# Semaphores by consumer for the second layer's loads, square roots on ScalarE, and ternary groups rounded by GpSimd alone, in a two-layer attention and feed-forward kernel

## The chip, the cores and the metric

The kernel runs as one launch on the eight cores of one Trainium2 chip. Each core computes four of the 32 sequences, and nothing is exchanged between cores. On a core five engines run at once and meet in semaphores: TensorE (PE in the profile, its weight loads PEld), VectorE (DVE), ScalarE (ACT), GpSimd (POOL) and SyncE (SP, which only issues DMAs here). The metric is the device time in microseconds (us) of the slowest core. Times of this kernel are the median of three runs.

## The reference

`x` is (32, 64, 256) in f32, `ctx_2048` the same shape. Four residual blocks follow each other, each on a layer-normed `x`. The first feed-forward and the group weights of the second are where the change works:

```python
def _act_quant(x):                                   # L0 feed-forward: one level per row
    scale = 127.0 / jnp.clip(jnp.max(jnp.abs(x), axis=-1, keepdims=True), 0.0001, None)
    return jnp.clip(jnp.round(x * scale), -128, 127) / scale
def _linear_bit(x, w, g):                            # _rmsnorm: g * x * rsqrt(mean(x*x) + 1e-8)
    return _act_quant(_rmsnorm(x, g)) @ _ternary_quant(w).T
h = silu(_linear_bit(x, w1, g1)) * _linear_bit(x, w2, g2);  y = _linear_bit(h, w3, g3)

w_g = w.astype(bf16).reshape(-1, 64)                 # L1 feed-forward: ternary groups of 64
scale = jnp.clip(jnp.mean(jnp.abs(w_g), axis=-1, keepdims=True), 1e-08, None)
q = jnp.clip(jnp.round(w_g / scale), -1, 1)
w_hat = (q * scale).reshape(w.shape);  w + (w_hat - w)           # all in bf16

x = x + L0_xattn(layernorm(x), ctx)      # 16 heads of 16 over 2048 keys, 8-bit fake quantization
x = x + L0_ffn(layernorm(x))             # 256 -> 1024 -> 256, ternary weights
x = x + L1_xattn(layernorm(x), ctx, itok)  # latent keys, rope, a mask of 9 keys
x = x + L1_ffn(layernorm(x))             # gate and up 256 -> 2 x 1024, down 1024 -> 256
```

## The kernel before, in words

A core holds its 256 rows of `x` as two tiles of 128 rows (t = 0, 1). The program has five stages, each a block in which every engine has its own list of instructions; a block ends when all engines have ended theirs, and the next begins then. Inside a block only semaphores order the engines, and an engine takes its own list strictly in order.

1. **Start** and **keys and values** (`l0_keys_values`): loads, projections and quantization for the first attention, and the ternary cut of the first feed-forward's weights.
2. **First attention** (`l0_attention`): 32 rounds n (16 heads by 2 row tiles). PE scores a round in two halves (L938), VectorE scales each half from PSUM and takes its minimum (L992), ScalarE takes the exponential to 8 bits (L1021), PE turns the result (L948), VectorE or ScalarE move it (L912, L914), GpSimd spreads it to bf16 (L1060), PE weighs the values (L962). At this block's start SyncE issues eight small loads for the second layer's attention (L750) and then five large ones (L761, L763); all eight small ones count one semaphore, `loaded`. In round 3 PE also computes the latent keys (`compress`, L782), and waits there for all eight. At its end GpSimd has made the mask (`mask`) and PE the rope keys (`spread`).
3. **First projection and feed-forward** (`l0_project_ffn`): PE turns the attention's rows (L1297) and projects them (L1302). VectorE adds the residual, measures the rows, multiplies by the two gains (L1209) and takes the largest of each row (L1213). The reciprocal root of the mean square is made by VectorE (`rsqrt`, L110 to L115: a first guess by integer arithmetic and three Newton steps, each instruction waiting for the one before). Then the rows are rounded to int8 and copied to bf16 (L1226, L1227), turned by PE (L1314), moved by ScalarE (L1151), multiplied by the gate and up weights (L1327), passed through Silu (L1157) and gated by VectorE (L1234). A second root of the same kind follows for the hidden rows (from L1239 to L1244), then a second rounding (`h16`, L1247 to L1250), turning (L1350), the down projection (L1355), and the query projection of the second layer (L1371 to L1271). Beside it PE and ScalarE fold weights of the second layer (`fold_queries`, `move_queries`, L826 and L832; `fold_values`, `move_folded`, L842 and L848), and short rows of matmuls without use keep PE busy (`keep_warm`, L863).
4. **Group weights**: six chunks `g_w` of 128 x 1024 bf16 (chunks 0 to 3 gate and up, 4 and 5 down). VectorE sums and scales them (L628 to L638). Per chunk GpSimd multiplies by the reciprocal (L646), rounds to int8 (L647); ScalarE takes the sign (`signs`, L653); GpSimd multiplies by the scale and makes the detour over the difference (L661, L662, L663). PE turns a chunk (`turn_groups`, L672), ScalarE moves it to its place (`move_groups`, L680, L683). Chunks 0 to 3 are made in stage 3, 4 and 5 in stage 5.
5. **Second attention and feed-forward** (`l1_attention_ffn`): queries by PE (L1636, L1640), rope by VectorE (L1509), scores in four batches b, masked by VectorE (L1515), their largest subtracted (b = 0 and 3 by VectorE at L1521, 1 and 2 by GpSimd at L1620), exponential (L1451), division (GpSimd at L1627, the last batch VectorE at L1532), values, output projection (L1672); then gate and up in four pieces (L1691), turning of the hidden rows (L1701) and the down projection (L1708), which needs chunks 4 and 5.

## Time and profile before

| | |
|---|---|
| runs | 305.74, 308.67, 308.02 us, median 308.02 |
| profiled execution | span 310.7 us on core 3, the slowest; the others 297.3 to 305.4 (no time beyond the span is recorded for it) |
| first attention, core 3 | 74.9 to 188.4 |
| projection and first feed-forward | 188.7 to 253.3 |
| second attention and feed-forward | 253.6 to 310.7 |
| VectorE, whole span | 248.0 us busy of 310.7 |

The page gives busy time by engine and the idle time ahead of each group of instructions with what ended it. The timeline rows quoted below have the start, the length and the engine of one instruction or of several alike, and in brackets how long the engine stood idle before it and which engine's work ended that.

### The profile page before, as it was taken

The page shows a single profiled execution, that of the slowest core. Times are in us where ns is not written, and L with a number is a line of the kernel's source. Part 1 is how long each engine was busy: PE and PEld are TensorE (multiplying, and loading weights), DVE is VectorE, ACT ScalarE, POOL GpSimd, SP SyncE. Part 2 cuts the span into 40 slices and gives each one's busy share as a digit, 9 for nine tenths or more (in the row PEclk, how much of TensorE's full clock was granted, in tenths as well). Part 3 has the DMA queues.
Part 4 walks back from the last instruction along what each step waited for, and adds up shares of the span by engine and source line. Part 5 has one row for each costly group of instructions (what it writes and reads, how often), then busy time and mean ns, then how long its engine had stood idle before and what let it go on. Part 6 is the DMA issues. An engine that isn't in the chain of part 4 may idle for free. (4 is left out here: it accounts for less than half of the span.)

```text
span 310.7 us, 4939 instructions; the slowest of 8 cores (297.3 to 310.7 us)
## 1 busy us (share of the span) xinstructions
PE 216.6 (70%) x1903; PEld 146.0 (47%) x1903; DVE 248.0 (80%) x465; ACT 168.6 (54%) x196; POOL 162.3 (52%) x105
## 2 busy tenths in 40 slices
PE   0675989857507878787877698921710889979996
PEld 0552665554104554444544465700200668957565
DVE  0469989996903999999999968899799885693785
ACT  1106729777722999999999953401730334355510
POOL 6004845532121678688897666995097039475000
PEclk9999988876655677868888855885765799999999
DMA  5999300001999600000000003000000000000001
GB/s 108 116 284 319 70 1 0 2 0 10 156 239 265 217 17 2 2 0 2 2 0 2 3 1 103 0 0 0 0 0 0 3 0 2 2 2 0 0 2 35
DMA packets 9975, 15.29 MB, mean 49 GB/s; under 512 B 1472, under 2 KB 7424, under 8 KB 9728
## 3 DMA queue, kind: packets, MB, share of 16 engines
q1 hardware_dynamic: 7616, 13.41, 17.0%
q0 software_dynamic: 2336, 1.57, 3.8%
q8 instruction: 15, 0.25, 0.3%
q14 instruction: 8, 0.07, 0.1%
HBM read 16.29 MB, written 0.26 MB: 53 GB/s over the span
## 5 line engine op out<-in xcount | busy, mean ns | idle before, releaser
L992 DVE TENSOR_SCALAR_CACHE_REDUCE neg_scores<-ps_s,neg_q_step 128x1024 f32<-128x1024 f32 x64 | 80.3, 1278 | 15.9 <-PE ps_s L938 15.4
L1060 POOL TENSOR_SCALAR probsT<-words 128x2048 bf16<-128x2048 uint8 x31 | 58.7, 1897 | 36.0 <-ACT words L914 24.7
L1021 ACT ACTIVATE probs<-neg_scores,exp_bias 128x2048 uint8<-128x2048 f32 x32 | 63.8, 1996 | 3.2 <-DVE exp_bias L997 3.2
L938 PE MATMUL ps_s<-kT,qT 128*128 128x512 bf16 x128 | 47.9, 469 | 3.1 <-DVE neg_scores L992 2.0
L948 PE MATMUL ps_w<-ident,probs 128*128 128x128 bf16 x244 | 23.7, 255 | 16.7 <-DVE words L912 12.5
L948 PEld LDWEIGHTS ps_w<-ident,probs 128*128 128x128 bf16 x244 | 19.3, 115 | 31.3 <-issue 28.6
L914 ACT ACTIVATE words<-ps_w 128x1024 uint16<-128x1024 uint16 x20 | 20.4, 1018 | 16.6 <-PE ps_w L948 16.6
L327 PE MATMUL ps_k<-w_qkv,condT 128*128 128x256 f32 x64 | 17.0, 426 | 12.1 <-DMA condT<-in_condT 9.6
L495 POOL TENSOR_TENSOR rest<-kf,parts 128x1024 f32<-128x1024 f32 x4 | 8.5, 2128 | 29.0 <-ACT parts L421 29.0
L962 PEld LDWEIGHTS ps_o<-v_int,probsT 128*128 128x128 bf16 x512 | 18.2, 100 | 11.5 <-issue 8.0
L646 POOL TENSOR_TENSOR g_hat<-g_w,g_inv 128x1024 bf16<-128x1024 bf16 x6 | 11.4, 1901 | 19.0 <-POOLq L1136 14.2
L327 PEld LDWEIGHTS ps_k<-w_qkv,condT 128*128 128x128 f32 x64 | 13.4, 216 | 15.3 <-issue 11.9
L962 PE MATMUL ps_o<-v_int,probsT 128*128 128x16 bf16 x512 | 18.1, 171 | 1.8 <-POOL probsT L1060 1.1
L354 PE MATMUL ps_v<-condT,w_qkv 128*128 128x512 f32 x32 | 16.6, 669 | 2.5 <-DVE q L517 1.8
L661 POOL TENSOR_TENSOR g_hat<-g_hat,g_scale 128x1024 bf16<-128x1024 bf16 x6 | 11.4, 1900 | 12.1 <-ACT g_hat L653 12.0
L662 POOL TENSOR_TENSOR g_hat<-g_hat,g_w 128x1024 bf16<-128x1024 bf16 x6 | 13.9, 2319 | 0.5
L938 PEld LDWEIGHTS ps_s<-kT,qT 128*128 128x128 bf16 x128 | 10.4, 108 | 7.2 <-DVE neg_scores L992 4.3
L374 PE MATMUL ps_t<-ident,parts 128*128 128x128 bf16 x128 | 10.0, 247 | 5.3 <-DVE kT L553 2.6
L663 POOL TENSOR_TENSOR g_w<-g_w,g_hat 128x1024 bf16<-128x1024 bf16 x6 | 13.0, 2175 | 0.5
L497 POOL TENSOR_TENSOR parts<-rest,parts 128x1024 bf16<-128x1024 f32 x4 | 9.7, 2424 | 5.8 <-ACT parts L425 5.8
L374 PEld LDWEIGHTS ps_t<-ident,parts 128*128 128x128 bf16 x128 | 9.1, 112 | 6.9 <-issue 4.9
L140 DVE BATCH_NORM_STATS2 stats_ln<-x 128x6 f32<-128x256 f32 x8 | 3.3, 425 | 10.6 <-DMA x<-in_x 10.4
(274 smaller groups left out, 517.3 us busy)
## 6 DMA issues: line engine op xcount, KB each, us to landing
condT<-in_condT SPq DMA_DIRECT2D x4, 512.0 KB, 10.4
w_o<-in_W_oH SPq DMA_DIRECT2D x1, 2048.0 KB, 23.2
w<-in_L_ffn_w1T SPq DMA_DIRECT2D x1, 1024.0 KB, 11.1
w<-in_L_ffn_w2T SPq DMA_DIRECT2D x1, 1024.0 KB, 13.0
w<-in_L_ffn_w3T SPq DMA_DIRECT2D x1, 1024.0 KB, 17.4
g_w<-in_L_ffn_w_gate_up POOLq DMA_DIRECT2D x1, 1024.0 KB, 22.3
uqT<-in_W_uqT SPq DMA_DIRECT2D x1, 768.0 KB, 11.1
wqr<-in_W_qr_twice SPq DMA_DIRECT2D x1, 768.0 KB, 19.9
```

The costliest lines, as they stand in the source:

```text
L327: last = pe.matmul(ps_k[:, i, :], condT[:, b, tok], w[:, b, D:2 * D], start=(b == 0), stop=(b == KB - 1))
L354: last = pe.matmul(ps_v[n % 2][:], w[:, b, 2 * D + c * P:2 * D + (c + 1) * P], condT[:, b, j * 512:(j + 1) * 512], start=(b == 0), stop=(b ...
L374: last = pe.transpose(ps_t[i % TURNED][:, a, :], rows[:, a, :], k.ident16[:])
L662: link(pool.tensor_tensor(hat, hat, w, ALU.subtract))
L663: pool.tensor_tensor(w, w, hat, ALU.add).then_inc(k.g_made, 1)
L914: eng.activation(to, source, ACT.Copy).then_inc(words_by_act, 1)
L938: last = pe.matmul(ps_s[m % SLOTS][:, j * 512:(j + 1) * 512], k.qT[:, t, h % 2, h // 2, :], k.kT[:, h // 2, cols], start=True, stop=True)
L948: last = pe.transpose(to, rows[:, b * P:(b + 1) * P], k.ident16[:])
L962: last = pe.matmul(k.ps_o[:, n * HD0:(n + 1) * HD0], probsT[:, n % BUFS, b, r, :], k.v_int[:, b, r, h * HD0:(h + 1) * HD0], start=(b + r = ...
L992: vec.tensor_scalar(neg[:, n % NEGS, c * HALF:(c + 1) * HALF], ps_s[m % SLOTS][:], k.neg_q_step[:, t, h:h + 1], None, ALU.mult, ALU.min, a ...
L1021: act.activation(probs[:, n % BUFS, :], neg[:, n % NEGS, :], ACT.Exp, bias=bias[:, n % BUFS:n % BUFS + 1], scale=-1.0, accum_out=k.expsum[ ...
L1060: pool.tensor_scalar(probsT[:, n % BUFS], flat(words[:, n % WORD_BUFS]).bitcast(U8).rearrange("p (b n r) -> p b r n", r=2, n=P), 1.0, 0.0, ...
```

## The change

The eight small loads are counted by four semaphores after who reads them: `latent_loaded` (the two that `compress` reads, now issued first), `mask_loaded`, `rope_loaded` and `query_loaded`. The roots of the first feed-forward go to ScalarE (`Sqrt`, scaled so that its result is a lower bound of the step), and VectorE makes step, reciprocal and level per row tile from it. The rows are rounded by ScalarE in f32, by adding a large constant (`ROUNDER`), turned by PE in f32, and the constant is taken off when ScalarE moves them. The other reciprocal roots stay Newton steps on VectorE, but as `tensor_scalar` on one column each. The groups lose ScalarE's sign: GpSimd clips to -1 and 1 while it rounds, and copies back to bf16. Only chunks 0 and 1 are turned in the first feed-forward; chunk 2 is still made there, chunks 3 to 5 in the last stage.

```diff
 def rsqrt(vec, link, y, v, tmp):
...
-        link(*[vec.scalar_tensor_tensor(tmp[:, c], y[:, c], v[:, c], y[:, c], ALU.mult, ALU.mult) for c in cols])
-        link(*[vec.scalar_tensor_tensor(y[:, c], tmp[:, c], 1.5, y[:, c], ALU.add, ALU.mult) for c in cols])
+        link(*[vec.tensor_scalar(tmp[:, c], y[:, c], y[:, c], v[:, c], ALU.mult, ALU.mult) for c in cols])
+        link(*[vec.tensor_scalar(y[:, c], tmp[:, c], 1.5, y[:, c], ALU.add, ALU.mult) for c in cols])
...
-def round_quotients(k, pool, n):
+def round_groups(k, pool, n):
...
-    pool.tensor_scalar(k.g_q8[:, two], k.g_hat[:, two], 1.0, 0.0, ALU.mult, ALU.add).then_inc(k.g_rounded, 1)
...
+    link(pool.tensor_tensor(hat, w, k.g_inv[:, n].unsqueeze(2).to_broadcast([P, NGR, GROUP]), ALU.mult))
+    link(pool.tensor_scalar(q8, hat, 1.0, -1.0, ALU.min, ALU.max))
+    link(pool.tensor_scalar(hat, q8, 1.0, 0.0, ALU.mult, ALU.add))
+    link(pool.tensor_tensor(hat, hat, k.g_scale[:, n].unsqueeze(2).to_broadcast([P, NGR, GROUP]), ALU.mult))
...
+def make_groups(k, pool, n):
+
+    round_groups(k, pool, n)
+    detour(k, pool, n)
...
     def compress(self, pe):
-        pe.wait_ge(self.loaded, self.n_loads * DMA)
+        pe.wait_ge(self.latent_loaded, 2 * DMA)
...
-EARLY_GROUPS = 4
+EARLY_GROUPS = 2
...
         @block.scalar
         def _(act):
+            act.activation(k.unused[:], k.ones[:, 0:1], ACT.Sqrt)
...
+            def root(t):
+                act.wait_ge(var_ready, t + 1)
+                act.activation(floor[:, t:t + 1], norm["var"][:, t:t + 1], ACT.Sqrt, scale=FLOOR * FLOOR).then_inc(floor_ready, 1)
...
+                    act.activation(rounded[:, t, j], xg[:, t, j], ACT.Identity, bias=k.consts[:, 0:1], scale=inv[:, t, j:j + 1]).then_inc(rounded_ready, 1)
...
-            signs(k, act, 2)
             square(1)
-            signs(k, act, 3)
+            for t in range(NT):
+                act.wait_ge(squared, NT)
+                act.activation(hfloor[:, t:t + 1], squares[:, t:t + 1], ACT.Sqrt, bias=k.consts[:, 2:3], scale=FLOOR * FLOOR / FF).then_inc(hfloor_ready, 1)
...
         @block.gpsimd
         def _(pool):
-            round_quotients(k, pool, 0)
-            for n in range(EARLY_GROUPS):
-                if n + 1 < EARLY_GROUPS:
-                    round_quotients(k, pool, n + 1)
-                detour(k, pool, n)
+            make_groups(k, pool, 0)
+            pool.wait_ge(level_ready, 2 * NT)
+            make_groups(k, pool, 1)
+            pool.wait_ge(h16_ready, NT)
+            make_groups(k, pool, 2)
...
-            warm(4)
+            warm(6)
...
-                pe.wait_ge(ints16_ready, t + 1)
+                pe.wait_ge(rounded_ready, 2 * t + 2)
...
-            warm(8)
             turn_rows(0)
...
+            turn_groups(k, pe, 0, ps_g[0])
...
-            pe.wait_ge(factors_ready, 1)
-            for n in range(2):
-                turn_groups(k, pe, n, ps_g[n])
+            pe.wait_ge(hinv_ready, 1)
+            keep_warm(pe, k.ps_o[:], k.ident16[:], k.tern[:, 0, 0:512], 6)
...
             norm(0)
-            move_groups(k, act, 5, ps_g4[1])
+            move_groups(k, act, 4, ps_g4[2])
             cut(0)
...
             cut(1)
-            for n in range(1, 2 * NT):
+            move_groups(k, act, 5, ps_g4[3])
+            silu(1)
+            for n in range(2, 2 * NT):
                 silu(n)
...
-            for n in range(EARLY_GROUPS, NR):
-                round_quotients(k, pool, n)
-            detour(k, pool, EARLY_GROUPS)
+            make_groups(k, pool, 3)
+            round_groups(k, pool, 4)
...
-            detour(k, pool, NR - 1)
+            detour(k, pool, 4)
+            make_groups(k, pool, 5)
...
+                pe.wait_ge(k.g_moved, NR)
                 pe.wait_ge(h_ready, n + 1)
...
             gate_up(0)
+            turn_groups(k, pe, 5, ps_g4[3])
             gate_up(1, of=range(2))
```

The program moves instructions by code written in another order; three places matter. The first is ScalarE in the first feed-forward, from the turned attention rows to the hidden rows' squares. Before (`f_qT` are the turned rows, `g_hat` the groups, `wqk` and `wvo` the folded weights):

```order
L1141 ACTIVATE attn_cols<-ps_ft,v_step 128x2x128 x2
L653 ACTIVATE g_hat<-g_q 128x1024 x2
L832 ACTIVATE wqk<-ps_fh 96x512 x2
L848 ACTIVATE wvo<-ps_fh 128x512 x3
L1151 ACTIVATE f_qT<-ps_ft 128x512
L1165 ACT_TABLE_LOAD
L1165 ACTIVATE unused<-ones 128x1
L1157 ACTIVATE f_sil<-ps_fh,f_level 128x512 x2
```

Now (`f_floor` is the root, `f_rounded` the rounded rows):

```order
L1147 ACT_TABLE_LOAD
L1147 ACTIVATE unused<-ones 128x1
L1150 ACTIVATE attn_cols<-ps_ft,v_step 128x2x128 x2
L838 ACTIVATE wqk<-ps_fh 96x512 x2
L1156 ACTIVATE f_floor<-var_ln 128x1
L854 ACTIVATE wvo<-ps_fh 128x512 x3
L1161 ACTIVATE f_rounded<-f_xg,consts,f_inv 128x256 x2
L1156 ACTIVATE f_floor<-var_ln 128x1
L1165 ACTIVATE f_qT<-ps_ft,consts 128x512
L1184 ACT_TABLE_LOAD
L1184 ACTIVATE unused<-ones 128x1
L1171 ACTIVATE f_sil<-ps_fh,f_level 128x512
```

The root stands between the moves of the folded weights, and the rounding behind them; a table load more stands at the block's start, and another follows the squares (L1195).

The second place is GpSimd in the last stage, up to its first part in the attention. Before, from the second chunk (5) of that stage on; two rows like the first two stand ahead of these:

```order
L646 TENSOR_TENSOR g_hat<-g_w,g_inv 128x1024 [waits g_scaled]
L647 TENSOR_SCALAR g_q<-g_hat 128x1024 [waits g_quotient_steps]
L661 TENSOR_TENSOR g_hat<-g_hat,g_scale 128x1024 [waits g_signed]
L662 TENSOR_TENSOR g_hat<-g_hat,g_w 128x1024 [waits g_detour_steps]
L663 TENSOR_TENSOR g_w<-g_w,g_hat 128x1024 [waits g_detour_steps]
L1620 TENSOR_TENSOR a_sm<-a_sm,a_top 128x512 [waits a1_shifted,a1_top_ready,g_made]
```

Now, from the second chunk (4) of that stage on; a whole chunk (3) of six instructions stands ahead of these rows:

```order
L653 TENSOR_SCALAR g_hat<-g_q 128x1024 [waits g_round_steps]
L654 TENSOR_TENSOR g_hat<-g_hat,g_scale 128x1024 [waits g_round_steps]
L1646 TENSOR_TENSOR a_sm<-a_sm,a_top 128x512 [waits a1_shifted,a1_top_ready,g_round_steps]
L1653 TENSOR_TENSOR a_probs<-a_ex,a_total 128x512 [waits a1_inverse_ready]
L661 TENSOR_TENSOR g_hat<-g_hat,g_w 128x1024
L662 TENSOR_TENSOR g_w<-g_w,g_hat 128x1024 [waits g_detour_steps]
L651 TENSOR_TENSOR g_hat<-g_w,g_inv 128x1024 [waits g_scaled,g_made]
```

Ten instructions stand ahead of the first subtraction for the attention where seven stood, and eight behind the last division where three stood.

The third is SyncE's queue at the start of the first attention. Before:

```order
L750 DMA cond_own<-in_condT 128x2x256
L750 DMA w_kvc<-in_W_kvc_twice 128x2x128
L750 DMA w_kr<-in_W_kr_twice 64x256
L750 DMA k_tabs<-in_rope_table 128x128
L750 DMA q_tab<-in_rope_table 128x64
L750 DMA key_index<-in_key_index 128x64
L750 DMA seg<-in_seg 128x4
L750 DMA w_dq<-in_L_xattn_W_dq 128x2x96
```

Now:

```order
L754 DMA w_kvc<-in_W_kvc_twice 128x2x128
L754 DMA cond_own<-in_condT 128x2x256
L754 DMA key_index<-in_key_index 128x64
L754 DMA seg<-in_seg 128x4
L754 DMA w_kr<-in_W_kr_twice 64x256
L754 DMA k_tabs<-in_rope_table 128x128
L754 DMA q_tab<-in_rope_table 128x64
L754 DMA w_dq<-in_L_xattn_W_dq 128x2x96
```

`w_dq` stays the last of the eight, and the two that `compress` reads stay the first two.

## Rows read from the trace of the kernel before

**Rows 1.** The page: span of the slowest core and of the others.

```profile
span 310.7 us, 4939 instructions; the slowest of 8 cores (297.3 to 310.7 us)
```

**Rows 2.** Timeline, round 3 of the first attention: start, length, engine, line, what, idle before.

```profile
74.89 0.37 SPq L750 DMA_DIRECT2D cond_own<-in_condT  x1
...
95.25 2.08 PE L782 MATMUL ps_o<-cond_own,w_kvc 128*128 128x256 f32 x4 [11.69 <-DMA w_dq<-in_L_xattn_W_dq]
...
98.22 1.28 DVE L992 TENSOR_SCALAR_CACHE_REDUCE neg_scores<-ps_s,neg_q_step 128x1024 f32<-128x1024 f32 x1 [12.47 <-PE ps_s L938]
```

**Rows 3.** The page's DMA issues: count, KB each, us from issue to landing.

```profile
w_kvc<-in_W_kvc_twice SPq DMA_DIRECT2D x1, 128.0 KB, 5.2
w_dq<-in_L_xattn_W_dq SPq DMA_DIRECT2D x1, 96.0 KB, 16.1
```

**Rows 4.** Waits of VectorE, core 1, first attention: total us, times, longest.

```profile
DVE neg_scores L992 <- PE ps_s L938: 8.5, 5, 7.3
```

**Rows 5.** Busy time (and count) by engine, 98 to 182 us; then clock, DMA, GB/s.

```profile
98.00:182.00 84.00, 65.03 (x818) 41.11 (x817) 81.30 (x154) 77.19 (x79) 65.02 (x38) 0.75 0.11 33
```

**Rows 6.** Timeline of VectorE, first feed-forward.

```profile
201.60 1.76 DVE L110 TENSOR_SCALAR rstd<-var_ln 128x2 int32<-128x2 int32 x1
...
206.49 2.22 DVE L114 SCALAR_TENSOR_TENSOR tmp_ln<-rstd,var_ln 128x1 f32<-128x1 f32 x2
...
226.36 2.45 DVE L1236 TENSOR_TENSOR f_hg<-f_h,gain 128x1024 f32<-128x1024 f32 x1
...
230.10 0.72 DVE L1239 TENSOR_SCALAR f_ms<-f_squares 128x2 f32<-128x2 f32 x1
...
241.01 0.16 DVE L1244 SCALAR_TENSOR_TENSOR f_hinv<-f_hinv,f_rms 128x2 f32<-128x2 f32 x1
...
242.75 0.69 DVE L1250 CAST f_h<-f_h 128x1024 bf16<-128x1024 int8 x1
```

**Rows 7.** Timeline of GpSimd, beside the first of the two roots.

```profile
206.45 2.11 POOL L662 TENSOR_TENSOR g_hat<-g_hat,g_w 128x1024 bf16<-128x1024 bf16 x1
```

**Rows 8.** Timeline of VectorE and GpSimd, last stage: one column beside a group.

```profile
283.39 0.15 DVE L160 TENSOR_SCALAR var_ln<-mv_ln 128x1 f32<-128x1 f32 x1
...
281.54 2.12 POOL L663 TENSOR_TENSOR g_w<-g_w,g_hat 128x1024 bf16<-128x1024 bf16 x1
```

**Rows 9.** Timeline of PE and ScalarE, first feed-forward to the next block's start.

```profile
188.72 1.87 PE L863 MATMUL ps_ft<-tern,ident 128*128 128x512 bf16 x4 [0.33 <-PEq L929]
190.38 1.06 PE L1297 MATMUL ps_ft<-ident,attn_rows 128*128 128x128 f32 x4
...
253.57 1.97 PE L1636 MATMUL ps_aq<-qc,wqr 96*128 96x256 f32 x8 [0.77 <-PEq L1136]
...
202.14 0.60 ACT L848 ACTIVATE wvo<-ps_fh 128x512 f32<-128x512 f32 x1 [0.31 <-PE ps_fh L842]
...
217.17 1.28 ACT L1165 ACT_TABLE_LOAD   x1
...
219.19 0.69 ACT L1157 ACTIVATE f_sil<-ps_fh,f_level 128x512 f32<-128x512 f32 x1 [0.52 <-PE ps_fh L1327]
```

**Rows 10.** Groups of GpSimd's instructions by shape: total us, mean ns, idle before.

```profile
L646 POOL TENSOR_TENSOR g_hat<-g_w,g_inv 128x1024 bf16<-128x1024 bf16 x6 | 11.4, 1901 | 19.0 <-POOLq L1136 14.2 <-POOLq L929 4.6
...
L647 POOL TENSOR_SCALAR g_q<-g_hat 128x1024 int8<-128x1024 bf16 x6 | 6.3, 1049 | 0.5
...
L775 POOL TENSOR_SCALAR g_q<-mask 128x256 f32<-128x256 f32 x1 | 1.1, 1098 | 0.1
```

**Rows 11.** Timeline of GpSimd, VectorE and PE, last stage.

```profile
270.32 1.04 POOL L1620 TENSOR_TENSOR a_sm<-a_sm,a_top 128x512 f32<-128x512 f32 x1 [4.46 <-DVE a_top L1517]
...
277.26 2.22 DVE L1532 TENSOR_TENSOR a_probs<-a_ex,a_total 128x512 f32<-128x512 f32 x1
...
288.39 2.97 PE L1691 MATMUL ps_aq<-wguT,h_parts 128*128 128x512 bf16 x13
...
293.79 0.60 PE L1701 MATMUL ps_ap<-ident,h_h 128*128 128x128 f32 x4
```

More of the change, by code:

```diff
@@ L1083, in l0_project_ffn @@
     cols = k.sb("attn_cols", [P, NT, KB, P])
-    xg = k.sb("f_xg", [P, NT, 2, D])
+    xg = k.sb("f_xg", [P, NT, 2, KB, P])
     amax = k.sb("f_amax", [P, NT, 2])
+    floor = k.sb("f_floor", [P, NT])
+    over = k.sb("f_over", [P, NT])
+    step = k.sb("f_step", [P, NT, 2])
     inv = k.sb("f_inv", [P, NT, 2])
     level = k.sb("f_level", [P, NT, 2])
-    q8 = k.sb("f_q8", [P, NT, 2, D], I8)
-    q16 = k.sb("f_q16", [P, NT, 2, KB, P], BF16)
+    rounded = k.sb("f_rounded", [P, NT, 2, KB, P])
     qT = k.sb("f_qT", [P, NT, 2, KB, P], BF16)
@@ L1161, in square @@
                 act.activation(junk[:], flat(h[:, t]), ACT.Square, accum_out=squares[:, t:t + 1]).then_inc(squared, 1)
+            root(0)
+            for a in range(EARLY_FOLDS):
+                move_folded(k, act, a, ps_vo[a % 2])
+            round_rows(0)
+            root(1)
             move_rows(0)
@@ L1166, in _ @@
             silu(0)
+            round_rows(1)
             silu(1)
@@ L1218, in _ @@
-            for t in range(NT):
-                if t == 1:
-                    centre(1)
-                    largest(1)
-                one = k.rstd[:, t:t + 1]
-                link(vec.tensor_scalar(amax[:, t], amax[:, t], one, 1e-4, ALU.mult, ALU.max))
-                link(vec.reciprocal(inv[:, t], amax[:, t]))
-                link(vec.tensor_scalar(inv[:, t], inv[:, t], one, 127.0, ALU.mult, ALU.mult))
-                link(vec.tensor_tensor(q8[:, t], xg[:, t], inv[:, t].unsqueeze(2).to_broadcast(shape), ALU.mult))
-                vec.tensor_copy(flat(q16[:, t]), flat(q8[:, t])).then_inc(ints16_ready, 1)
-                vec.tensor_tensor(level[:, t], amax[:, t], k.level_127[:, 0:2], ALU.mult).then_inc(level_ready, 1)
@@ L1229, in _, with largest @@
-            vec.wait_ge(level_ready, NT)
+                link(vec.bn_stats(norm["stats"][:, t, :], k.x[:, t, :]))
+                link(vec.bn_aggr(norm["mv"][:, t, :], norm["stats"][:, t, :]))
+                link(vec.tensor_scalar(norm["var"][:, cols[t]], norm["mv"][:, t, 1:2], 1e-5, norm["rms_eps"], ALU.add, ALU.mult))
+                vec.tensor_scalar(norm["var"][:, cols[t]], norm["var"][:, cols[t]], norm["mv"][:, t, 1:2], None, ALU.add).then_inc(var_ready, 1)
+            def largest(t):
+                link(vec.scalar_tensor_tensor(xg[:, t].rearrange("p j b n -> p j (b n)"), k.x[:, t, :].unsqueeze(1).to_broadcast(shape),
+                                              norm["mv"][:, t, 0:1], gains[:], ALU.subtract, ALU.mult))
+                link(vec.tensor_reduce(amax[:, t], xg[:, t].rearrange("p j b n -> p j (b n)"), AX.X, ALU.max, apply_absolute_value=True))
@@ new lines, in steps @@
+            def steps(t):
+                vec.wait_ge(floor_ready, t + 1)
+                one = floor[:, cols[t]]
+                link(*[vec.tensor_scalar(step[:, t, j:j + 1], amax[:, t, j:j + 1], 1 / 127.0, one, ALU.mult, ALU.max) for j in range(2)])
+                for j in range(2):
+                    vec.reciprocal(inv[:, t, j:j + 1], step[:, t, j:j + 1]).then_inc(inv_ready, 1)
+                link(vec.reciprocal(over[:, cols[t]], one))
+                for j in range(2):
+                    vec.tensor_scalar(level[:, t, j:j + 1], step[:, t, j:j + 1], over[:, cols[t]], k.level_floor[:, j:j + 1], ALU.mult, ALU.mult).then_inc(level_ready, 1)
@@ L1230, in _ @@
+            vec.wait_ge(k.biased, 1)
+            vec.wait_ge(gains_loaded, 3 * DMA)
+            attended(0)
+            largest(0)
+            steps(0)
+            attended(1)
+            largest(1)
+            steps(1)
+            vec.wait_ge(level_ready, 2 * NT)
             for t in range(NT):
@@ L1250, in _ @@
             vec.tensor_copy(flat(h16[:, 1]), h8[:]).then_inc(h16_ready, 1)
-            for t in range(NT):
-                vec.wait_ge(h_turned, t + 1)
-                vec.tensor_copy(hT[:, t], ps_hT[t]).then_inc(hT_ready, 1)
+            link(*[vec.reciprocal(hover[:, c], hfloor[:, c]) for c in cols])
+            link(*[vec.tensor_scalar(hlevel[:, c], hstep[:, c], hover[:, c], k.level_floor[:, 2:3], ALU.mult, ALU.mult) for c in cols])
+            vec.wait_ge(h_turned, 1)
+            vec.tensor_copy(hT[:, 0], ps_hT[0]).then_inc(hT_by_vec, 1)
             group_sums(k, vec, 4, 5)
@@ L1364, in _ @@
             last.then_inc(xc_turned, 1)
-            pe.wait_ge(added, NT)
-            for n in range(2, EARLY_GROUPS):
-                turn_groups(k, pe, n, ps_g[n])
+            turn_groups(k, pe, 1, ps_g[1])
             pe.wait_ge(xcT_ready, 1)
+            pe.wait_ge(k.query_loaded, 2 * DMA)
             for t in range(NT):
```

178 lines of the change are left out of this document (86 added, 92 removed).

## The prediction

> **What bounds the kernel now.** I read the spans of the cores first: the slowest takes 310.7 us, the quickest 297.3 [rows 1], so what differs between cores counts. Then I read the timeline stage by stage, asking which wait ends last in each, and three stretches stand out in which the program waits for something that is not its bound.
>
> The first is in round 3 of the first attention. PE stands 11.7 us before the latent keys, and VectorE 12.5 us behind it [rows 2]. What ended PE's wait was `w_dq`, which `compress` does not read; the weights that it reads landed 5.2 us after their issue, `w_dq` 16.1 us after its own [rows 3]. On core 1 the same wait of VectorE is 7.3 us [rows 4], so its length is what the loads need on each core. Behind it VectorE is busy 81.3 of 84 us [rows 5]: the attention is VectorE's, and a pause of VectorE there is lost in full.
>
> The second and the third are the two reciprocal roots of the first feed-forward. Their instructions are one or two columns wide, yet single rows last 1.76 and 2.22 us [rows 6]. Beside the latter GpSimd has a row of 2.11 us, from 206.45 to 208.56 [rows 7], and VectorE's pair, issued at 206.49, ends at 208.71: it waits for that instruction's end, and as each link waits for the one before, the chain moves at GpSimd's pace. Not all narrow instructions do: a `tensor_scalar` on one column takes 0.15 us in the middle of a GpSimd row of 2.12 us [rows 8]. From the first such row to the factors of the second root the stage has next to no other work on its path.
>
> In the last stage the queries, scores and output products follow each other on PE with gaps of a microsecond; GpSimd's part there starts with a subtraction at 270.32, which waited for VectorE [rows 11].
>
> **The change part by part.** I move each event from its place in the profiled execution (core 3).
>
> *Loads.* `compress` now waits for the first two loads of the queue. They are issued from 74.89 on, and with a landing of 5.2 us for the nearest row they are there by 80.6; PE comes to `compress` at 95.25 - 11.69 = 83.6 [rows 2, 3]. No wait is left. Of VectorE's 12.5 us I take 12.3; between 7.3 (core 1) and 12.5 is what a core can gain. The mask, the rope keys and the query product read theirs 70 us later or more. Gain **12.3**.
>
> *First root, up to the first Silu.* Before, Silu starts at 219.19 [rows 9]. Now, in order: two warming products more ahead of the turned rows, at 1.87 / 4 = 0.47 each, some 0.8 us later [rows 9]. The chain of the tile is five VectorE instructions without a two-column root, and its root a ScalarE instruction on one column, which runs between ScalarE's moves of folded weights. It is hidden by these: they end at 202.74 + 0.8 = 203.6 [rows 9]. Then ScalarE rounds the two halves, some 1.1 us (its width lies between the 0.60 us for 512 columns and a fixed part; 0.5 to 0.6 each) to 204.7; PE turns four f32 squares, 1.06 us [rows 9], to 205.8; ScalarE moves them, 0.6, and loads Silu's table, 1.28 and a dummy of 0.2 [rows 9], to 207.7. Gain 219.2 - 207.7 = **11.5**. The table load for the first root stands ahead of work that waits for PE, and costs nothing; should that cover go, 1.5.
>
> *Second root, Silu to factors.* Before, 219.19 to 241.17 [rows 6, 9]. Out goes the Newton chain, 230.10 to 241.17, 11.1 us [rows 6]; in come a step and two reciprocals, 0.6. The square roots lie beside the product with the gains and its largest value, 2.45 us or more [rows 6], which covers a second table load of 1.28 and two roots of 0.2. But GpSimd now makes chunk 1 from the levels on, beside the gating. The two products with the gains read two SBUF operands, as the row at 226.36 does, which took 2.45 us beside a group [rows 6]; each can wait up to one GpSimd instruction, 1.9 to 2.1 [rows 7, 10]. One such wait is in the time before; I add 1.8 for the other and for the rounding of the second tile between two Silus. Gain 10.5 - 1.8 = **8.7**.
>
> *Factors to the block's end.* Before, 241.17 to 253.57, 12.4 us [rows 6, 9]. GpSimd now makes chunk 2 here, from the rounded hidden rows on, 243.44 in the old place [rows 6], so 2.3 us after the factors. A chunk is two products with a broadcast (1.90), a clip and a copy (1.05 by the nearest row [rows 10]), and a subtraction and an addition (2.12 [rows 7, 8]): 10.1, with the gaps 10.6. VectorE's centring of the rows waits for one of these and holds up another by 0.6, and the block's change takes 0.3. Together 13.8 to 14.3: GpSimd ends last. **Loss 1.7** (0 if VectorE's path stays the longer, 3.5 if both centrings wait).
>
> *Last stage.* GpSimd has a whole chunk (10.6) and four instructions (6.2) to do from 253.57 on: free at 270.4, and its subtraction started at 270.32 [rows 11]. It fits by nothing. VectorE's own subtraction of batch 0 falls into this work and waits up to 1.9; I take 1.5 for both. PE turns chunk 2 in the queries, 0.5 by the row of four f32 squares [rows 11]. The last batch's division waited for 1.90 before (2.22 in all [rows 11]), now for 2.12 of a detour: 0.5 with what follows. GpSimd's rest, two instructions (4.3, blocked 0.8) and a chunk (10.6), begins at some 277 [rows 11] + 2 and ends at 294.7. PE has done its first gate and up piece, twelve products, by 291.1 + 2.5 = 293.6 [rows 11] and then wants chunk 5: 1.1, and 0.4 for turning it. ScalarE moves chunk 5 (1.0) only behind the second tile's cut, and PE's turning of the hidden rows, 293.79 before [rows 11], waits for that: 1.5. **Loss 5.5** (2 if subtraction and chunk meet no one, 9 if every collision costs a whole GpSimd instruction).
>
> The other Newton roots, now a column at a time, change by some tenths; the loads of the first stage are as they were. Sum: -12.3 - 11.5 - 8.7 + 1.7 + 5.5 = -25.3, so 285.4 for the profiled 310.7. The median of the runs is 308.02, 0.991 of that span: **283 us**.
>
> **The price that no row has.** GpSimd's clip is a `tensor_scalar` with minimum and maximum. The rows have multiply and add at 1.05 us for 1024 columns, and a comparison with a multiplication at 1.10 for 256 [rows 10], four times as dear by column: the clip costs 1.05 to 4.3. Below 1.05 no row lies for 1024 columns. I take 1.05, as it writes the same int8 from the same bf16 as the row that it replaces; the upper end makes the first rival. The Trainium skill (GPSIMD Engine Reference, section 4.1, Engine selection) has one-input work on GpSimd at roughly line rate; the row of 1.05 us agrees, that of the comparison does not. By that sentence the sum stays -25.3, by the comparison it is -12.5.
>
> **Rivals.**
>
> *The clip is as dear as the comparison.* Each chunk takes 3.2 us more. On the path lie chunk 2 (it ends the block), chunk 3 and the first half of 4 (ahead of the subtraction), and chunk 5: 4 x 3.2 = 12.8, so 298.2, by the median 295.5. For it: the comparison's row, at four times the price. Against: it is f32, and compares. Chance 0.25.
>
> *GpSimd becomes the bound, and the kernel slower.* The same four places decide: at 25.3 / 4 = 6.3 us more for a clip nothing is gained, at 7.1 more, 8.2 us each, it is 1% slower. That is 1.9 times the comparison's rate; at 10 us it would be 321 by the profile, 318 by the median. No row shows such a price. The Trainium skill (GPSIMD Engine Reference, section 3.1, Elementwise) gives about 12 cycles an element for data-dependent branching; an estimate from that page, at its 1.2 GHz, is 10 us for 1024, and no row here shows whether a clip branches. Chance 0.03.
>
> *The load wait stays.* If the two loads land after 83.6, with eight cores loading at once, or the five large loads come ahead, up to 11.7 us [rows 2] remain: 297, by the median 294.5. Against it speak 3 us in hand. Chance 0.05.
>
> **How the numbers follow.** The forecast has 0.64, with a range of its own from 277 to 289 (the bounds of the last three terms, and 7.3 instead of 12.3 for the loads on whichever core is then the slowest); the rivals have 0.33, and 0.03 is left to gains below 277. The range of eight in ten reaches from the forecast into the first rival: 277 to 297. Faster by over 1% (what a measurement of this kernel can tell from no change): 0.95, from all cases but the second rival and remains; within 1% 0.02; slower 0.03.
>
> **What would show it.** In the changed profile: no idle time of PE ahead of the latent keys, and the attention shorter by some 12 us on core 3's like; no Newton rows in the first feed-forward, Silu 18 to 20 us after the block's start instead of 30, its block some 46 us long instead of 65; GpSimd the last to end it; the clip's mean on GpSimd near 1.05. The last stage should be 60 to 66 us instead of 57, with PE waiting for chunk 5 ahead of its second gate and up piece. A clip above 4 us, or a GpSimd row ahead of the first subtraction that ends 5 us after VectorE's largest values, would make the prediction wrong.

## The result, and the profile after

The changed kernel takes **282.53 us** (median of 4 runs, 281.78 to 284.31) against 306.88 for the kernel before in the same comparison (305.53 to 308.67): a ratio of 0.923, with a 95% interval from 0.915 to 0.930. The predicted time was 283. Medians here and below are of all of a kernel's runs, while ratios leave out those with one half of the cores slowed or over 1.5% above the kernel's fastest. The profiled execution took 283.28 us; its slowest core is core 5 with a span of 281.5, and the eight lie between 275.4 and 281.5.

Each time below runs from one event to the next: the block of the first feed-forward starts with VectorE's first reciprocal, then come the first Silu, the end of the factors (the reciprocals of the second root's steps), and the first query product.

| us | before, core 3 | predicted | after, core 5 | after, all cores |
|---|---|---|---|---|
| start to block | 188.7 | 176.4 | 172.9 | 168.7 to 172.9 |
| block to first Silu | 30.5 | 19.0 | 18.3 | 14.9 to 18.4 |
| Silu to factors | 22.0 | 13.3 | 13.1 | 10.6 to 13.1 |
| factors to queries | 12.4 | 14.1 | 16.1 | 16.1 to 18.1 |
| queries to end | 57.1 | 62.6 | 61.1 | 61.1 to 63.5 |
| span | 310.7 | 285.4 | 281.5 | 275.4 to 281.5 |

In the view of the waits (tile and line, what it waited for, us in all, how often, the longest), VectorE on core 5 in the attention:

```profile
DVE neg_scores L998 <- PE ps_s L944: 3.0, 5, 1.0
```

The 12.47 us of [rows 2] and the 7.3 of [rows 4] are gone; no wait for scores longer than 1.0 is left here, and none longer than 1.4 on any core.

The tail of the block on core 5, VectorE, GpSimd and PE (timeline: start, duration, engine, line, operation, idle time before and what ended it):

```profile
204.05 0.22 DVE L1267 RECIPROCAL f_hinv<-f_hstep 128x1 f32<-128x1 f32 x2
...
211.83 3.17 DVE L1288 TENSOR_SCALAR f_xc<-x,mv_ln 128x256 f32<-128x256 f32 x2
...
219.64 0.42 DVE L1295 COPY qc<-ps_fh 96x256 f32<-96x256 f32 x1
...
206.53 1.90 POOL L651 TENSOR_TENSOR g_hat<-g_w,g_inv 128x1024 bf16<-128x1024 bf16 x1 [5.22 <-issue]
...
210.77 1.89 POOL L654 TENSOR_TENSOR g_hat<-g_hat,g_scale 128x1024 bf16<-128x1024 bf16 x1
212.74 2.12 POOL L661 TENSOR_TENSOR g_hat<-g_hat,g_w 128x1024 bf16<-128x1024 bf16 x1
214.93 2.12 POOL L662 TENSOR_TENSOR g_w<-g_w,g_hat 128x1024 bf16<-128x1024 bf16 x1
...
215.06 0.69 PE L1388 MATMUL ps_fh<-ident,f_xc 128*128 128x128 f32 x2 [1.76 <-DVE f_xc L1288]
...
216.43 2.02 PE L1395 MATMUL ps_fh<-w_dq,f_xcT 128*128 128x96 f32 x8
...
220.36 1.97 PE L1665 MATMUL ps_aq<-qc,wqr 96*128 96x256 f32 x8 [0.76 <-PEq L1144]
```

GpSimd ends chunk 2 at 217.05, 3.3 us before the queries: it does not end the block. It costs in another way. The two centrings (L1288) take 3.17 us. The first ends at 212.81, behind GpSimd's L654 (212.66), the second at 215.00, behind its L661 (214.86), and PE stands 1.76 us for the second. The projection of the queries behind this pause (L1395) takes 2.02 us, at a granted clock of 0.50 from 216.0 to 218.4 us. The same two steps in the kernel before, core 3, where the clock was 1.00:

```profile
248.80 0.62 DVE L1264 TENSOR_SCALAR f_xc<-x,mv_ln 128x256 f32<-128x256 f32 x2
...
250.63 1.09 PE L1371 MATMUL ps_fh<-w_dq,f_xcT 128*128 128x96 f32 x8
```

On cores 1, 3 and 4 the same eight query products take 3.75 us instead of 1.97. Core 1, the row and the window around it (the third number from the end is the granted clock):

```profile
213.28 3.75 PE L1665 MATMUL ps_aq<-qc,wqr 96*128 96x256 f32 x8 [0.76 <-PEq L1144]
...
213.30:218.00 4.70, 4.70 (x15) 3.78 (x16) 3.52 (x6) 0.00 (x0) 4.45 (x4) 0.59 0.00 0
```

A granted clock of 0.59 there means mostly the lower of the two levels, 1.2 GHz; from 218 us on it is 1.00.

The last stage on core 5, PE:

```profile
259.59 0.62 PE L677 MATMUL ps_ap<-ident,g_w 128*128 128x128 bf16 x8 [0.94 <-POOL g_w L662]
...
264.48 0.66 PE L1732 MATMUL ps_ap<-ident,h_h 128*128 128x128 f32 x4 [1.43 <-ACT wpT L688]
```

PE waits 0.94 us for chunk 5 and 1.43 for its move. GpSimd's clip, the price that no row had (groups by form: count, busy time, mean in ns, idle before):

```profile
L652 POOL TENSOR_SCALAR g_q<-g_hat 128x1024 int8<-128x1024 bf16 x6 | 6.2, 1040 | 0.5
L779 POOL TENSOR_SCALAR g_q<-mask 128x256 f32<-128x256 f32 x1 | 1.1, 1101 | 0.1
```

It takes 1.04 us, as the copies do; the comparison is four times as dear by column here too.

### The profile page after: what moved, and what is told of

Its sections match the earlier page's. It is cut to its first block and busy times, and to the rows that moved or that the text cites. A ratio compares the mean times of both kernels' runs of the same rounds, so it can differ in the third digit from the quotient of the medians.

```text
span 281.5 us, 4949 instructions; the slowest of 8 cores (275.4 to 281.5 us)
## 1 busy us (share of the span) xinstructions
PE 209.7 (74%) x1903; PEld 140.6 (50%) x1903; DVE 230.4 (82%) x449; ACT 169.2 (60%) x202; POOL 169.1 (60%) x114
## 3 DMA queue, kind: packets, MB, share of 16 engines
q1 hardware_dynamic: 7616, 13.41, 16.6%
## 5 line engine op out<-in xcount | busy, mean ns | idle before, releaser
L1027 ACT ACTIVATE probs<-neg_scores,exp_bias 128x2048 uint8<-128x2048 f32 x32 | 63.8, 1996 | 2.8 <-DVE exp_bias L1003 2.5
L944 PE MATMUL ps_s<-kT,qT 128*128 128x512 bf16 x128 | 41.4, 411 | 3.6 <-DVE neg_scores L998 2.4
L954 PE MATMUL ps_w<-ident,probs 128*128 128x128 bf16 x244 | 20.9, 234 | 21.4 <-DVE words L918 13.6
L954 PEld LDWEIGHTS ps_w<-ident,probs 128*128 128x128 bf16 x244 | 16.3, 105 | 35.0 <-issue 31.8
L968 PEld LDWEIGHTS ps_o<-v_int,probsT 128*128 128x128 bf16 x512 | 17.5, 99 | 11.3 <-POOL probsT L1066 2.9
L379 PE MATMUL ps_t<-ident,parts 128*128 128x128 bf16 x128 | 9.0, 231 | 7.5 <-DVE kT L558 2.8
L661 POOL TENSOR_TENSOR g_hat<-g_hat,g_w 128x1024 bf16<-128x1024 bf16 x6 | 13.6, 2265 | 0.4
L944 PEld LDWEIGHTS ps_s<-kT,qT 128*128 128x128 bf16 x128 | 9.5, 102 | 6.6 <-DVE neg_scores L998 4.4
L379 PEld LDWEIGHTS ps_t<-ident,parts 128*128 128x128 bf16 x128 | 8.1, 104 | 8.9 <-issue 5.2
L654 POOL TENSOR_TENSOR g_hat<-g_hat,g_scale 128x1024 bf16<-128x1024 bf16 x6 | 11.7, 1958 | 0.5
L359 PEld LDWEIGHTS ps_v<-condT,w_qkv 128*128 128x128 f32 x32 | 6.4, 208 | 8.7 <-issue 8.6
## 6 DMA issues: line engine op xcount, KB each, us to landing
w<-in_L_ffn_w1T SPq DMA_DIRECT2D x1, 1024.0 KB, 13.1
```

What stands on the lines that cost most here:

```text
L359: last = pe.matmul(ps_v[n % 2][:], w[:, b, 2 * D + c * P:2 * D + (c + 1) * P], condT[:, b, j * 512:(j + 1) * 512], start=(b == 0), stop=(b ...
L379: last = pe.transpose(ps_t[i % TURNED][:, a, :], rows[:, a, :], k.ident16[:])
L661: link(pool.tensor_tensor(hat, hat, w, ALU.subtract))
L944: last = pe.matmul(ps_s[m % SLOTS][:, j * 512:(j + 1) * 512], k.qT[:, t, h % 2, h // 2, :], k.kT[:, h // 2, cols], start=True, stop=True)
L954: last = pe.transpose(to, rows[:, b * P:(b + 1) * P], k.ident16[:])
L968: last = pe.matmul(k.ps_o[:, n * HD0:(n + 1) * HD0], probsT[:, n % BUFS, b, r, :], k.v_int[:, b, r, h * HD0:(h + 1) * HD0], start=(b + r = ...
```

## The experiments

Ratios are to the kernel before, run on the same chip in the same comparison; the changed kernel stands at 0.923 in two of them. Runs of one kernel differ by 1 to 2%, so that an edit worth 1 to 3 us is judged by the stages of the trace.

### The loads alone

```
-        pe.wait_ge(self.loaded, self.n_loads * DMA)
+        pe.wait_ge(self.latent_loaded, 2 * DMA)
```

(and the loads' order and the other consumers' waits as in the change, in the kernel before)

> The kernel before, with nothing changed but the loads: in the new order and counted by consumer. Theory (the wait of the latent keys was the whole loss): PE's idle time of 7 to 12.5 us ahead of them goes, VectorE's behind it too, and the block of the feed-forward starts that much earlier with its 64.6 us and the last stage's 57 us unchanged: 295 to 300 us by the median, ratio 0.96 to 0.98. Rival 1 (the wait hid another one, for the probabilities or for GpSimd): under 3 us gained, 304 or more. Rival 2 (the pause also lowered the clock for the rest of the attention, where the granted clock was 0.74 to 0.78 on most cores): the attention behind the pause gets shorter too, over 13 us gained, 294 or less, and the granted clock of the stretch from 100 to 160 us rises from 0.78 towards the 0.95 to 1.0 of the changed kernel.

297.68 us, ratio 0.967 (0.961 to 0.974). On its slowest core:

```profile
DVE neg_scores L993 <- PE ps_s L939: 3.4, 5, 1.4
```

From VectorE's first score to the block the eight cores took 104.4 to 113.1 us before, of which VectorE's longest wait was 7.3 to 12.5; without that wait the median is 97.7. Here the median is 97.6 (95.4 to 99.2). So the wait was the loss, to its full length, and no more than it that these spreads could tell. On core 0 PE's clock is higher here, as the second rival has it, but the loads did not raise it: core 6 had the full clock before, with a wait of 8.2 us. Core 0 and core 6 from 100 to 130 us before, then core 0 here (busy us of PE, PEld, DVE, ACT, POOL with counts; the granted clock is the third number from the end):

```profile
100.00:130.00 30.00, 22.97 (x303) 14.78 (x307) 29.43 (x57) 28.30 (x29) 24.62 (x15) 0.78 0.07 28
...
100.00:130.00 30.00, 20.21 (x313) 12.93 (x317) 30.00 (x60) 28.77 (x30) 24.76 (x14) 1.00 0.03 9
...
100.00:130.00 30.00, 19.24 (x289) 12.09 (x291) 30.00 (x60) 29.08 (x31) 25.38 (x15) 1.00 0.11 42
```

The run of the next section keeps the wait (7.6 to 12.2 us) and has 1.00 in this stretch on seven of its eight cores. VectorE is busy 29.4 to 30 of 30 us at either clock, so a faster PE gave no time there.

### Old roots, GpSimd nearly idle

```
+    two, many = n % 2, 1 if n < EARLY_GROUPS else NGR
-    link(pool.tensor_tensor(k.g_hat[:, two], k.g_w[:, n], ...
+    link(pool.tensor_tensor(k.g_hat[:, two, 0:many], k.g_w[:, n, 0:many], ...
```

(in the kernel before, and so in each step of a chunk)

> The kernel before, with its old roots, in which the four early chunks are made in the first of their groups alone (the rest of them stays unrounded): GpSimd is next to free in the first feed-forward. Theory (the links of the two root chains last as long as GpSimd's instructions beside them): with no change to the chains themselves the first falls from 12.3 us and the second from 9.6 us to 2.5 to 3 us each, the products with the gains to 1.2 us, and the block from 64.6 us to 42 to 46 us; the kernel takes 285 to 289 us. Rival (the links wait for something of VectorE's own, as the two-column form): the chains stay above 8 us.

280.05 us, ratio 0.918 (0.911 to 0.924). The second chain's first and last links, and before and behind them, on core 4:

```profile
204.23 0.17 DVE L1241 TENSOR_SCALAR f_ms<-f_squares 128x2 f32<-128x2 f32 x1
...
204.84 0.35 DVE L114 SCALAR_TENSOR_TENSOR f_tmp<-f_rms,f_ms 128x1 f32<-128x1 f32 x2
...
206.53 0.23 DVE L115 SCALAR_TENSOR_TENSOR f_rms<-f_tmp,f_rms 128x1 f32<-128x1 f32 x2
```

With not one instruction of the chain changed, 204.44 to 206.76, 2.3 us, instead of 9.6, and the first chain 2.3 instead of 12.3. The block takes 39.5 to 41.8 us instead of 64.6 to 65.9, less than the 42 to 46 expected. So what the block lost beyond some 40 us was the chunks' company, not the roots: 17 of the 25 us are the two chains, which GpSimd alone can have held up; the same edit also shortens ScalarE's four signs, so that the other 8 are not split between the two engines. The changed kernel's block, at 43.0 to 47.6 us, still holds some of this loss.

The run raises a rival that no run settles. In the changed kernel GpSimd also waits for the levels and for the rounded rows, and on core 5 it stands idle while the steps of both roots are made (184.62 to 189.78 and 203.68 to 204.27 us):

```profile
189.91 1.90 POOL L651 TENSOR_TENSOR g_hat<-g_w,g_inv 128x1024 bf16<-128x1024 bf16 x1 [6.14 <-issue]
...
206.53 1.90 POOL L651 TENSOR_TENSOR g_hat<-g_w,g_inv 128x1024 bf16<-128x1024 bf16 x1 [5.22 <-issue]
```

How much of the block's gain comes from the roots on ScalarE and how much from GpSimd's new order is therefore not shown. An old chain beside an idle GpSimd takes 2.3 us by the rows above, so the new order alone could give most of it (an estimate).

### The narrow root alone

```
-        link(*[vec.scalar_tensor_tensor(tmp[:, c], y[:, c], v[:, c], y[:, c], ALU.mult, ALU.mult) for c in cols])
+        link(*[vec.tensor_scalar(tmp[:, c], y[:, c], y[:, c], v[:, c], ALU.mult, ALU.mult) for c in cols])
```

> The kernel before, with nothing changed but the reciprocal root's instructions: one column each, and tensor_scalar in place of scalar_tensor_tensor. Theory (a link that reads two SBUF operands of VectorE stands until GpSimd's instruction ends, one-column tensor_scalar does not): the first chain of the feed-forward, 12.3 us (201.60 to 213.93), and the second, 9.6 us (230.85 to 240.41), each take some 3.3 us; 9 and 6 us gained, less up to 3 for the second tile's product, which then meets GpSimd: 293 to 296 us, the block 50 to 53 us instead of 64.6. Rival (what counts is that the roots leave VectorE, any narrow instruction waits): no gain, 305 to 308.

300.84 us, ratio 0.977 (0.972 to 0.982): half of what was expected, with the block at 58.4 to 59.6. The chain itself did what the theory said. Core 0, VectorE from the chain's last step on, then GpSimd:

```profile
197.49 0.34 DVE L115 TENSOR_SCALAR rstd<-tmp_ln,rstd 128x1 f32<-128x1 f32 x2
197.86 1.67 DVE L1223 TENSOR_SCALAR f_amax<-f_amax,rstd 128x2 f32<-128x2 f32 x1
...
199.76 1.96 DVE L1225 TENSOR_SCALAR f_inv<-f_inv,rstd 128x2 f32<-128x2 f32 x1
...
202.48 2.22 DVE L1227 CAST f_q<-f_q 128x512 bf16<-128x512 int8 x1
...
224.15 2.56 DVE L1247 TENSOR_SCALAR f_hg<-f_hg,f_hinv 128x1024 f32<-128x1024 f32 x1
226.75 2.49 DVE L1248 TENSOR_SCALAR f_h<-f_hg 128x1024 bf16<-128x1024 f32 x1
...
197.61 1.90 POOL L661 TENSOR_TENSOR g_hat<-g_hat,g_scale 128x1024 bf16<-128x1024 bf16 x1
```

The chain takes 3.1 us (194.78 to 197.83). But GpSimd has as much to do as before, and what comes next now meets it: L1223 ends with GpSimd's L661, at 199.5; L1227 takes 2.22 instead of 0.43 us, and behind the second root L1247 and L1248 take 2.5 each instead of 0.75 and 0.69. The wait was not taken away; about half of it was handed on, and factors to queries take 16.6 to 18.9 us instead of 12.4. The expectation had counted one such meeting.

### The old root in the changed kernel

```
-        link(*[vec.tensor_scalar(tmp[:, c], ...
+        link(*[vec.scalar_tensor_tensor(tmp[:, c], ...
```

> The changed kernel with the old root put back (scalar_tensor_tensor, two columns at once in its first two links) in the four places that still use it; the two roots of the first feed-forward stay on ScalarE. Theory (the link waits for GpSimd): the chain ahead of the queries meets the end of chunk 2, 1 to 3 us; the first tile's norm in the last stage lies beside chunk 5 and takes 5 to 9 us instead of 2.3, the second tile's one wait more; 287 to 293 us against some 282.5. Rival (as these chains are short and PE has other work, they are covered): 282 to 284.

285.97 us, ratio 0.932 (0.923 to 0.940), some 0.9% above the changed kernel and just below the 287 expected; the intervals overlap. Core 4, the first tile's norm in the last stage, and GpSimd beside it:

```profile
251.41 0.78 DVE L114 SCALAR_TENSOR_TENSOR tmp_ln<-rstd,var_ln 128x1 f32<-128x1 f32 x1
...
252.43 0.89 DVE L114 SCALAR_TENSOR_TENSOR tmp_ln<-rstd,var_ln 128x1 f32<-128x1 f32 x1
...
253.55 1.76 DVE L114 SCALAR_TENSOR_TENSOR tmp_ln<-rstd,var_ln 128x1 f32<-128x1 f32 x1
...
251.14 1.04 POOL L652 TENSOR_SCALAR g_q<-g_hat 128x1024 int8<-128x1024 bf16 x1
252.26 1.04 POOL L653 TENSOR_SCALAR g_hat<-g_q 128x1024 bf16<-128x1024 int8 x1
253.39 1.89 POOL L654 TENSOR_TENSOR g_hat<-g_hat,g_scale 128x1024 bf16<-128x1024 bf16 x1
```

Each link ends within 0.03 us of the GpSimd instruction beside it (252.19 and 252.18, 253.32 and 253.30, 255.31 and 255.28), whether that reads one operand or two. The norm takes 4.9 us instead of 2.5, less than the 5 to 9 expected, since every second link slips into GpSimd's gap. The last stage takes 62.8 to 63.8 us on the five cores that start their queries at the full clock, 61.1 to 61.3 on such cores of the changed kernel: the narrow root is worth 1.5 to 2.7 us there, though the totals alone don't show it.

### Chunk 2 made small

```
+    many = 1 if n == 2 else NGR
-    hat, q8, w = k.g_hat[:], k.g_q8[:], k.g_w[:, n]
+    hat, q8, w = k.g_hat[:, 0:many], k.g_q8[:, 0:many], k.g_w[:, n, 0:many]
```

> The changed kernel, in which GpSimd makes only the first group of each row of chunk 2 (the rest of that chunk stays unrounded; all else as it is): GpSimd is free between the factors of the second root and the queries. Theory, as the prediction had it (GpSimd ends the block last): the block would end with VectorE's chain, 12.4 to 13 us behind the factors. What the changed kernel's trace suggests instead: GpSimd ends 3 us before the queries, and it costs by holding up the two centrings (3.2 us instead of 0.6); without it 13.5 us behind the factors instead of 16.1 to 18.1, 2 to 3 us gained, 279.5 to 280.5 us. Rival (the time goes to PE's turning, its warming products and its clock, and VectorE's waits are beside it): under 1 us, 281.5 to 282.5.

276.73 us, ratio 0.899 (0.893 to 0.905). The centrings are back to their old length (core 4):

```profile
207.19 0.62 DVE L1290 TENSOR_SCALAR f_xc<-x,mv_ln 128x256 f32<-128x256 f32 x2
```

Factors to queries 12.9 to 15.1 us instead of 16.1 to 18.1: 3 us, as the trace suggested. The last stage is 61.1 to 61.7 on every core, and no core starts its queries at the low clock (1.97 us for the eight products), which cost three cores of the changed kernel up to 2 us. The total gained more than expected, about 6 us; 3 and up to 2 are these two, the rest lies within what runs differ by.

### Mending the tail, the last stage, and the first root

```
-                vec.tensor_scalar(flat(xc[:, t]), k.x[:, t, :], k.norm2["mv"][:, t, 0:1], None, ALU.subtract).then_inc(centred, 1)
+                act.activation(flat(xc[:, t]), k.x[:, t, :], ACT.Identity, bias=less[:, t:t + 1]).then_inc(centred, 1)
```

> The changed kernel, in which ScalarE centres the rows ahead of the query weights (identity with minus the mean as bias) instead of VectorE; GpSimd makes chunk 2 as before. Theory (the two centrings' wait for GpSimd's instructions, 3.2 us instead of 0.6, is what the tail of the block loses, and PE's pause behind it lowers its clock for the first queries): factors to queries 13.5 to 15 us instead of 16.1 to 18.1, the last stage some 61.2 us on all cores (61.1 to 63.5 now), 278 to 280.5 us by the median. It cannot be shorter than GpSimd's own end, which is 12.8 us behind the factors. Rival (any path there waits for GpSimd or PE as long): 282 to 283.

282.18 us, ratio 0.911 (0.902 to 0.920). Factors to queries are 13.9 on all eight cores, as expected, and now GpSimd does end the block: chunk 2 ends at 217.09 on core 1 and the queries start at 218.20. Three cores still start their queries at the low clock (3.3 to 3.4 us for the eight products, behind a pause of PE of 1.94 to 1.98 us for the block's end) and keep a last stage of 62.8 to 62.9, so that part of the expectation missed.

```
-            turn_groups(k, pe, 5, ps_g4[3])
-            gate_up(1, of=range(2))
+            gate_up(1)
             turn_x(1)
-            gate_up(1, of=range(2, PARTS))
+            turn_groups(k, pe, 5, ps_g4[3])
```

> The changed kernel with chunk 5 turned behind the second tile's rows instead of between the first two gate and up pieces, into another bank, and waited for ahead of the projection instead of ahead of the hidden rows' turning. Theory (PE's waits of 0.94 us for GpSimd and 1.43 us for ScalarE's move are the loss): the last stage 1.5 to 2.4 us shorter, 280 to 281.5 us. Rival (VectorE's norm of the second tile, whose subtraction waits 1.3 us for GpSimd, is as late): under 0.7 us gained, 282 to 283.

281.55 us, ratio 0.905 (0.896 to 0.913). The last stage takes 59.1 to 59.4 us on five cores (61.1 in the changed kernel) and 60.9 to 61.5 on the three that start it at the low clock: 2 us. PE's two waits are gone; 0.51 us for the second tile's rows is left.

```
-            for j in range(2):
-                move_queries(k, act, j, ps_qk[j])
...
             root(0)
+            move_queries(k, act, 0, ps_qk[0])
+            round_rows(0)
+            move_queries(k, act, 1, ps_qk[1])
             for a in range(EARLY_FOLDS):
                 move_folded(k, act, a, ps_vo[a % 2])
-            round_rows(0)
```

> The changed kernel, in which ScalarE takes the first tile's root and its rounding ahead of the moves of the folded weights instead of behind. The prediction had the first root hidden by these moves; by the trace the root waits 3 us for them (ready at 181.1, run at 184.3) and VectorE behind it 2.1 us. Theory (they are on the path): the first Silu and all behind it 1.5 to 2.5 us earlier, 280 to 281.5 us. Rival (PE's folded products end at the same time whatever ScalarE does, and the turned rows wait for these): under 0.7 us.

287.16 us, ratio 0.925 (0.916 to 0.935): no gain; the first Silu comes 16.4 to 20.3 us after the block's start (14.9 to 18.4 in the changed kernel). Core 7, ScalarE and then PE:

```profile
182.75 1.09 ACT L1158 ACTIVATE f_rounded<-f_xg,consts,f_inv 128x256 f32<-128x256 f32 x2 [2.64 <-DVE f_inv L1240]
...
184.85 1.98 PE L848 MATMUL ps_fh<-w_o,uvT 128*64 128x256 f32 x8 [5.09 <-ACT wvo L854]
188.66 3.59 PE L1350 MATMUL ps_fh<-tern,f_qT 128*128 128x512 bf16 x8 [0.78 <-ACT f_qT L1162]
```

ScalarE stands at the rounding for VectorE, the moves of the folded weights stand behind it, PE waits 5.09 us for these, and its next products run at the low clock (3.59 instead of 1.90, at a granted clock of 0.50). Neither theory had that: the step was taken out from behind its cover and put ahead of what others wait for.

The three edits together:

> The three edits together: centring on ScalarE, chunk 5 turned late, root and rounding of the first tile ahead of the folded weights. Each acts at another place of the path, so the gains should add: 274 to 278 us against some 282.5. If GpSimd's three chunks in the block become its bound, or the last stage's subtraction then waits for chunk 4, less: 278 to 280.

280.89 us, ratio 0.905 (0.897 to 0.914). The gains of the first two are in the trace, factors to queries 13.9 and the last stage 59.0 to 59.1 on six cores; the loss of the third is there too, the first Silu at 20.3 on three cores. They don't all add.

The changed kernel again, the first two edits, and these with the root alone ahead of the moves and VectorE's wait for the gains behind the first tile's sum:

> The changed kernel once more, beside the two that follow: 281 to 284 us, and the stages as in its first trace. It is the base for the two.

> The changed kernel with the centring on ScalarE and chunk 5 turned late, without the earlier root and rounding. By the traces of each alone: factors to queries 13.9 us instead of 16.1 to 18.1, where GpSimd's end is now the bound, and the last stage 59 to 61 us instead of 61 to 63.5: 3 to 5 us less than the changed kernel in the same call. Rival (the gains of one edit are eaten by the other's place): under 2 us.

> As the one before, and with the first tile's root alone (not its rounding) ahead of the folded weights, and the wait for the gains behind the first tile's sum instead of ahead of it. In the kernel with root and rounding ahead, ScalarE stood at the rounding for VectorE, the moves of the folded weights behind it were late, PE paused 5.1 us and its products ran at half clock; with the root alone nothing that waits stands ahead of the moves. Theory: the second tile's chain is some 2 us earlier on the cores whose VectorE waited for the root, 1 to 2 us less than the one before. Rival (PE's folded products and the turning behind them set the pace of both tiles): no change.

Medians of six runs each, in the order above: 282.04 (280.11 to 283.47; ratio 0.923, 0.918 to 0.929), **279.26** (273.56 to 279.90) and 279.64 (277.22 to 280.99; ratio 0.916, 0.911 to 0.920). Centring on ScalarE and turning chunk 5 late thus beat the changed kernel too, by some 2.8 us, 1%, with every run below all of the changed kernel's; its six runs lie in two groups, 273.6 and 275.1, and 279.0 to 279.9, so how much it gains is not settled closer than 1 to 2.7%. The stages say the same: 40.9 to 43.5 us for the block (43.0 to 47.6), 59.0 to 59.2 for the last stage on seven cores (61.1 to 63.7). The earlier root adds nothing that the total can show. In its one trace the first Silu comes after 14.9 to 15.5 us on six cores (on three without it), but after 18.3 on one, so that between its theory and its rival the matter stays open.

## Why the prediction was right, and where it was not

- **Loads.** Right in mechanism and size: 12.3 was predicted, the wait was 12.47, and with the loads alone the attention shortens by the wait, in the median of the cores. The profiled start-to-block came out 3.5 us shorter still, 2.2 of them because core 3 had begun its first score late (75.7 us, 69.7 to 75.0 on the others; 73.5 on core 5 now), and 1.2 in an attention of 99.4 instead of 100.6 without the wait. The first is a core's luck in the start, which the sum carried over.
- **First root.** 11.5 predicted, 12.2 measured on the slowest core. That its root is covered by the moves of folded weights holds for the first tile: on core 5 the root ends at 184.52, and the rounding starts at 187.17, as the last move ends; taking it ahead of them gave nothing in the total. That the gain is all due to the roots' move is not shown, as GpSimd idles there too. The 14.9 us on some cores was not foreseen. On core 5 the block's first product after the attention runs at the low clock (L1326, 3.73 us at a granted clock of 0.50; 1.99 on core 1 at 1.00), as it did on core 3 before (3.78).
- **Second root.** 8.7 predicted, 8.9 measured. The products with the gains took 2.92 and 2.53 us, a wait each, as assumed.
- **Factors to the block's end: the step that failed.** "GpSimd ends last" was wrong, and the term too small: 1.7 predicted, 3.7 measured on core 5, 3.7 to 5.7 over the cores, above the bound of 3.5 given for both centrings waiting. On core 5 both wait, 2.55 us in all, and 0.93 is the projection at the low clock behind PE's pause (2.02 instead of 1.09). The prediction reckoned GpSimd's occupation to its end, and one wait and a hold-up of 0.6, instead of asking which wide VectorE instruction meets it and what PE's clock does behind the pause.
- **Last stage.** 5.5 predicted, 4.0 measured on the profiled core. The waits for chunk 5 were sized well (1.1, 0.4 and 1.5 against 0.94, some 0.5 and 1.43). Too dear were the collisions and the turning ahead of the gate and up pieces, 2.5 for some 0.6: VectorE's subtraction of batch 0 met no wait (0.69 us), GpSimd's L654 took 2.25 instead of 1.90, and its own subtraction, due at 237.0, started at 237.54. Some 0.5 of the 4.0 is not traced. On three cores the low clock of the first queries adds 2 us, which the prediction did not see.
- **Clip.** 1.04 us, the forecast's end of the range, which closes the first two rivals. The Trainium skill's sentence on one-input work at line rate (GPSIMD Engine Reference, section 4.1, Engine selection) holds for the clip and not for the comparison (1.10 us for a quarter of the columns).
- **The sum.** Its span was 285.4 and 281.5 came: a loss too small by 2.0, one too large by 1.5, two gains short by 0.9, and 3.5 in the start, most of it luck. That the time by the median agrees within 0.5 us is luck: the span was 3.9 too long, the factor 0.991, for an execution that was slower than its median, took 2.6 off, and the changed kernel's median lies 1.0 above its profiled span.

## What to carry to other kernels

Price a narrow VectorE chain beside GpSimd by what GpSimd does, not by its own width, and before rewriting it, let GpSimd do nothing once: that run gives all there is to gain from its absence. A wait for a busy neighbour goes to the next instruction of the same kind when one chain is freed, so that work has to be moved to another engine or another time, not only rewritten. Before an instruction is moved up in an in-order queue, ask what it will wait for there and who stands behind it.
